# A graph network's diffusion with two standing float32r parts and streamed edge counts

### What is the reference?

```python
norm = dinv[row] * dinv[col]            # edges and one self loop per node, dinv = deg ** -0.5
t_norm = softmax(t, axis=0)             # 10 x 128
def step(h, _):
    h = segment_sum(norm[:, None] * h[row], col, num_segments=N)
    return (h, h)
_, hs = scan(step, x, None, length=9)
y = t_norm[0] * x + einsum('kf,knf->nf', t_norm[1:], hs)
out = relu(y @ init_weight + y @ root_weight + bias)
```

### What does the change do?

The counts are kept scaled by 2^-110 (`SMALL`), and the self loops are added to the saved copy in the early stage, not to `C` in the diffusion. In the diffusion the row parts are now stationary: two float32r parts of a source block, 128x128 each (one matrix holds both for the half-filled last block). The counts are the moving operand, 448 columns of one parity at a time, in seven products per part; odd columns are read in place as 32-bit words, even columns are first copied to float32r tiles. Of a source block's four ranges, VectorE copies two (448 columns each), and one ScalarE instruction of 896 columns copies the other two. The result of a step stands transposed (features x nodes), so it is multiplied and added in that form, turned back by TensorE in 25 transposes, and split again by ScalarE and VectorE straight from PSUM. The first and last six source blocks of a step are run range by range. The output product takes the transposed rows directly.

```diff
+                        e.activation(first.of(C, j), windows_in(j)[:, 1:, 0:WIN], ACT.Copy, scale=SMALL).then_inc(l0_counted, 1)
...
+                        e.activation(CT[i % 2], banks[:, 7, :].bitcast(BF16)[:, 0:QUAD * P], ACT.Copy, scale=LARGE, accum_out=indeg_in[:, q, b:b + 1]).then_inc(l1_evicted, 1)
...
+                e.wait_ge(adj_saved, PIECES_SAVED)
+                own = bass.AP(tensor=adj_rows.tensor, offset=0, ap=[[CW, P], [NP // 2 + P // 2, NB], [1, P // 2]])
+                e.dma_start(own, at(loops_at, [NB, P // 2])).then_inc(adj_saved, 16)
+                e.wait_ge(adj_saved, ADJ)
                 for g in range(2):
...
+                for b in range(NB):
+                    x = e.scalar_tensor_tensor(loops[:, b, :], identb, SMALL, C[:, b, b * P:(b + 1) * P], ALU.mult, ALU.add)
+                x.then_inc(loops_made, 1)
                 for b in range(NB):
                     e.tensor_reduce(odeg1[:, b:b + 1], C[:, b, :], AX_X, ALU.add)
...
+        HALFW = 448
+        RANGES = [(0, 2 * HALFW), (2 * HALFW, 2 * HALFW), (4 * HALFW, 2 * HALFW), (6 * HALFW, HALFW)]
+        TILES = 8
+        C_odd, C_even = counts[:, :].bitcast(F32R), counts[:, :].bitcast(BF16).rearrange("p (b d) -> p b d", d=NP)
+        T_even = rounded("counts_even", tiles_at, TILES * HALFW)
+        U_parts = rounded("u_parts", U_at, UW)
...
-                def loops(j):
-
-                    e.wait_ge(back[j].sem, back[j].at((48, 16, 32, 16, 16)[j]))
-                    for sb in PIECES[j]:
-                        for p, q in ((0, P),) if sb < LAST else ((0, HALF), (HALF, P)):
-                            own = C[p:q, sb, sb * P:sb * P + q - p]
-                            x = e.tensor_tensor(own, own, identb[p:q, p:q], ALU.add)
-                    x.then_inc(d_loops, 1)
...
+        LAG = 6
+        END = NB - LAG
+
+        def visits():
+
+            plan = []
+            for s in range(STEPS - 1):
+                order = SOURCES if s == 0 else tuple(range(NB))
+                if s:
+                    plan += [(s, sb, (r,)) for r in range(4) for sb in order[:LAG]]
+                plan += [(s, sb, (0, 1, 2, 3)) for sb in order[LAG if s else 0:END]]
+                plan += [(s, sb, (r,)) for r in range(4) for sb in order[END:]]
+            return plan
...
+            VISITS = visits()
+            PIECE = [(s, sb, r) for s, sb, ranges in VISITS for r in ranges]
+            FULL = 4 * NB
+            FIRST = [sum(len(v[2]) for v in VISITS[:i]) for i in range(len(VISITS))]
+            COUNT = len(PIECE)
+            AHEAD = 5
+            assert COUNT == FULL * (STEPS - 1)
+            paired = [len(ranges) == 4 for s, sb, ranges in VISITS for r in ranges]
+            by_act = lambda n: PIECE[n][2] < 2 if paired[n] else n % 2 == 0
+            evens = [sum(by_act(m) == by_act(n) for m in range(n + 1)) for n in range(COUNT)]
+            range_end = [FULL - LAG * (3 - r) for r in range(4)]
+            order_of = lambda s: SOURCES if s == 0 else tuple(range(NB))
...
+            TURNS = [(0, 0, 4, 0), (0, 4, 3, 1), (1, 7, 4, 2), (1, 11, 3, 3), (2, 14, 4, 4), (2, 18, 3, 7), (3, 21, 4, 6)]
+            NT = len(TURNS)
+            places = [range_end[0] + 1, range_end[0] + 3, range_end[1] + 1, range_end[1] + 3, FULL + 1, FULL + 3, FULL + 5]
+            turn_at = {FULL * s + place: (s, t) for s in range(STEPS - 2) for t, place in enumerate(places)}
...
+            def even_counts(e, n):
+
+                s, sb, r = PIECE[n]
+                if n >= TILES:
+                    piece_done(e, n - TILES)
+                if s == 0:
+                    ends.wait(e, sb)
+                into = tile(n)[:, 0:RANGES[3][1]] if r == 3 else tile(n)
+                return into, even_columns(sb, r)
...
+            def pe(e):
+                def matmuls(v):
+
+                    s, sb, ranges = VISITS[v]
+                    order = order_of(s)
+                    e.wait_ge(d_hi, NB * s + order.index(sb) + 1)
+                    e.wait_ge(d_split, NB * s + order.index(sb) + 1)
+                    if s == 0:
+                        ends.wait(e, sb)
+                    parts = 1 if sb == LAST else 2
+                    for j in range(parts):
+                        weight = U_parts[:, sb * 2 * D + j * D:sb * 2 * D + (j + 1) * D]
+                        start, stop = sb == order[0] and j == 0, sb == order[-1] and j == parts - 1
+                        for i, r in enumerate(ranges):
+                            n = FIRST[v] + i
+                            d0, w = RANGES[r]
+                            if start and s:
+                                e.wait_ge(d_summed, 4 * (s - 1) + r + 1)
+                                if 2 * r in freed:
+                                    e.wait_ge(d_split, NB * s + freed[2 * r])
+                            if r < 3:
+                                w0 = sb * NP // 2 + d0 // 2
+                                e.matmul(banks[:, 2 * r, 0:HALFW], weight, C_odd[:, w0:w0 + HALFW], start=start, stop=stop)
+                            if j == 0:
+                                e.wait_ge(d_even_act if by_act(n) else d_even_dve, evens[n])
+                            if r < 3:
+                                x = e.matmul(banks[:, 2 * r + 1, 0:HALFW], weight, tile(n), start=start, stop=stop)
+                            else:
+                                x = e.matmul(banks[:, 6, 0:w], weight, tile(n)[:, 0:w], start=start, stop=stop)
+                            if j == parts - 1:
+                                x.then_inc(d_mm, 1)
...
+                def turn(s, t):
+                    r, b0, n, bank = TURNS[t]
+                    e.wait_ge(d_summed, 4 * s + r + 1)
+                    if bank == 7 and s == 0:
+                        e.wait_ge(h_copied.sem, h_copied.at(len(PAIRS)))
+                    elif bank == 7:
+                        e.wait_ge(d_split, NB * s + b0 + n)
+                    for q in range(n):
+                        b = b0 + q
+                        c0 = b * P - RANGES[r][0]
+                        rows = P if b < LAST else HALF
+                        x = e.transpose(turned_in(bank, q, rows), turned_sum(r)[:, c0:c0 + rows], ident)
+                    x.then_inc(d_turned, 1)
...
+                def high(s, t):
+                    r, b0, n, bank = TURNS[t]
+                    e.wait_ge(d_turned, NT * s + t + 1)
+                    for q in range(n):
+                        b = b0 + q
+                        rows = P if b < LAST else HALF
+                        e.activation(u_part(b, 0, rows), turned_in(bank, q, rows), ACT.Copy, scale=rows_of(dinv2l, b, rows)[:, b:b + 1]).then_inc(d_hi, 1)
...
+                for n in range(-8, COUNT):
+                    m = n + AHEAD
+                    if 0 <= m < COUNT and paired[m] and PIECE[m][2] == 0:
+                        s, sb, r = PIECE[m]
+                        if m + 1 >= TILES:
+                            piece_done(e, m + 1 - TILES)
+                        if s == 0:
+                            ends.wait(e, sb)
+                        k = m % TILES * HALFW
+                        both = C_even[:, sb, 0:4 * HALFW].rearrange("p (i two) -> p i two", two=2)[:, :, 0]
+                        e.activation(T_even[:, k:k + 2 * HALFW], both, ACT.Copy).then_inc(d_even_act, 2)
+                    elif 0 <= m < COUNT and by_act(m) and not paired[m]:
+                        into, counts = even_counts(e, m)
+                        e.activation(into, counts, ACT.Copy).then_inc(d_even_act, 1)
+                    if n % 2 == 0 and (n + 8) // 2 < NB:
+                        high_first((n + 8) // 2)
+                    if n in pair_at:
+                        kept(pair_at[n])
+                    if n in turn_at:
+                        high(*turn_at[n])
...
+                def low(s, t):
+                    r, b0, n, bank = TURNS[t]
+                    e.wait_ge(d_turned, NT * s + t + 1)
+                    e.wait_ge(d_hi, NB * (s + 1) + b0 + n)
+                    for q in range(n):
+                        b = b0 + q
+                        rows = P if b < LAST else HALF
+                        e.scalar_tensor_tensor(u_part(b, 1, rows), turned_in(bank, q, rows), rows_of(dinv2l, b, rows)[:, b:b + 1], u_high(b, rows),
+                                               ALU.mult, ALU.subtract).then_inc(d_split, 1)
...
+                def summed(s, r):
+
+                    k = STEPS - 2 - s
+                    d0, w = RANGES[r]
+                    rows = turned_sum(r)
+                    piece_done(e, FULL * s + range_end[r] - 1)
+                    e.wait_ge(d_rows_in[r % 2], 16 * (2 * s + r // 2 + 1))
...
+                        two = rows.rearrange("p (i two) -> p i two", two=2)
+                        e.scalar_tensor_tensor(two[:, :, 1], two[:, :, 1], tn[:, k:k + 1], banks[:, 2 * r, 0:HALFW], ALU.mult, ALU.add)
```

(173 more changed lines are left out.)

370 lines of the change are left out of this document (157 added, 213 removed).

### What did one profiled run look like?

The page is one execution under the profiler, slowest core; times in us unless marked ns, Lnnn a source line. Parts: engine busy times, 40 slices in busy tenths (PEclk is TensorE's granted clock), DMA queues, the critical chain, the costliest instruction groups (busy, mean ns, idle before and its releaser), DMA issues.

```text
span 2890.5 us, 56948 instructions
## 1 busy us (share of the span) xinstructions
PE 2566.6 (89%) x15047; PEld 1904.8 (66%) x15146; DVE 1612.6 (56%) x6530; ACT 988.9 (34%) x4923; POOL 1419.4 (49%) x1668
## 2 busy tenths in 40 slices
PE   3877777885699999998999999887999999999998
PEld 2554655553599999985777777784666666666665
DVE  5655665885465556644656647486444444444432
ACT  3666766763233333332434424473000000000000
POOL 3777777200777777715777767313222222222210
PEclk9976665796555555559989859998999999999999
DMA  3233233312434434414444434254000000000011
GB/s 88 63 119 119 64 119 121 102 41 70 110 105 106 106 105 110 130 34 119 110 108 106 106 97 107 68 173 189 18 17 17 17 17 17 17 17 17 17 34 41
DMA packets 200221, 227.28 MB, mean 79 GB/s; under 512 B 63279, under 2 KB 163320, under 8 KB 199640
## 3 DMA queue, kind: packets, MB, share of 16 engines
q0 software_dynamic: 50176, 131.74, 16.9%
q1 hardware_dynamic: 138974, 86.45, 9.9%
q10 hardware_dynamic: 10746, 5.37, 0.6%
HBM read 183.92 MB, written 39.48 MB: 77 GB/s over the span
## 4 chain that ended last, share of the span: by engine, by line
PE 71%; issue 9%; DVE 6%; POOL 5%; DMA 4%; ACT 3%; ACTq 1%; DVEq 0%; SPq 0%; POOLq 0%
PE banks L2626 30%; PE banks L1712 5%; PE banks L1654 5%; PE banks L1713 5%; POOL arena L222 5%; PE banks L1715 3%; PE banks L1718 3%; PE banks L723 3%; PE banks L930 2%; PE banks L726 2%; DMA arena<-h_table,arena 2%; PE banks L1716 2%; PE banks L1670 1%; PE banks L750 1%; DMA arena<-gat_table,arena 1%
## 5 line engine op out<-in xcount | busy, mean ns | idle before, releaser
L2626 PE MATMUL banks<-arena 128*128 128x384 bf16 (+1 forms) x5475 | 879.8, 324 | 0.0
L2626 PEld LDWEIGHTS banks<-arena 128*128 128x128 bf16 x5475 | 535.7, 98 | 341.7
L222 POOL DMA_INDIRECT arena<-value_table,arena x392 | 398.6, 1017 | 306.0 <-DMA ed_table<-arena 186.9
L222 POOL DMA_INDIRECT arena<-gat_table,arena x392 | 394.5, 1006 | 206.8 <-issue 87.1
L222 POOL DMA_INDIRECT arena<-h_table,arena x392 | 375.1, 957 | 119.4 <-issue 85.9
L2609 POOL TENSOR_TENSOR arena<-arena 128x128 f32<-128x128 f32 x225 | 102.9, 457 | 647.3 <-DVE arena L2683 639.0
L2677 DVE TENSOR_REDUCE arena<-banks 128x128 f32<-128x384 f32 x225 | 125.3, 557 | 364.2 <-PE banks L2626 356.9
L2667 ACT ACTIVATE arena<-arena 128x128 bf16<-128x128 f32 (+1 forms) x200 | 61.9, 309 | 731.2 <-DVE arena L2683 731.2
L723 PE MATMUL banks<-arena 128*128 128x425 bf16 x392 | 198.2, 506 | 95.3 <-ACT arena L779 84.8
L726 PEld LDWEIGHTS banks<-arena 128*128 128x128 f32 x784 | 211.4, 294 | 76.2 <-issue 68.2
L1654 PE MATMUL banks<-arena 128*128 128x512 bf16 (+1 forms) x902 | 245.5, 365 | 13.8 <-issue 11.7
(11 more groups left out here) (295 smaller groups left out, 4477.3 us busy)
## 6 DMA issues: line engine op xcount, KB each, us to landing
adj_rows<-arena SPq DMA_DIRECT2D x5, 4000.0 KB
arena<-adj_rows SPq DMA_DIRECT2D x2, 7200.0 KB, 21.8
arena<-h_rows SPq DMA_DIRECT2D x225, 64.0 KB, 1.8
arena<-ed_table SPq DMA_DIRECT2D x784, 0.5 KB
arena<-h_table,arena POOLq DMA_INDIRECT x392
arena<-value_table,arena POOLq DMA_INDIRECT x392
arena<-gat_table,arena POOLq DMA_INDIRECT x392
arena<-adj_rows SPq DMA_DIRECT2D x2, 1600.0 KB, 6.3
```

The lines of the kernel that those rows point to most:

```text
L222: return e.indirect_dma_start(into, None, table, bass.IndirectOffsetOnAxis(ap=index.bitcast(U32), axis=0))
L2626: x = e.matmul(acc[:, 0:w], C[:, sb, db * P:(db + 1) * P], old[:, sb, 0:w], start=(sb == 0), stop=(sb == LAST))
```

### How long did it take before?

| what | us |
|---|---|
| median of 3 runs | 2878.16 |
| the profiled execution | 2892.24 |
| its span in the profile | 2890.5 |
| diffusion on the chain that ended last: first matmul (L2637) at | 1968.99 |
| last step's output product (L2534) at | 2880.83 |
| TensorE busy, share of the span | 89% |
| VectorE / ScalarE / GpSimd busy, share of the span | 56% / 34% / 49% |

### Did it help?

The kernel now needs 7.4% less time.

| | before | after |
|---|---|---|
| median of 10 runs, us | 2877.96 | 2667.65 |
| ratio of the means, 95% interval | | 0.9261, 0.9232 to 0.9290 |
| span of the profiled execution, us | 2890.5 | 2674.8 |
| first matmul of the diffusion at, us | 1968.99 | 1969.68 |
| from there to the end of the span, us | 921.5 | 705.1 |

The whole gain lies in the diffusion: 921.5 - 705.1 = 216.4 us, less 0.7 us of a later start, is the 215.7 us between the two spans. The prediction had 251 - 9 = 242 us.

A forecast was written before the change was run, and what follows sets the result against it. TensorE alone was taken to bound the diffusion: matmuls 576, transposes 43, turned input and output product 10 and waits 32 us gave 661 us, 251 less; 2878 - 251 + 9 = 2636, predicted as 2640 us, range 2585 to 2725.

The forecast's parts named there:

- the sum: Whole kernel: the old time less the diffusion's gain plus the early stage's addition, 2878 - 251 + 9 = 2636 us.
- The size of a matmul: Diffusion: one float32r pass at the bf16 rate, 187 ns per 448-column matmul, 64 us a step, 576 us.
- The rival of half the rate: Diffusion: float32r streams at half the bf16 rate, matmuls cost 576 us more, about 3212 us; slower overall had chance 0.09.
- The turn between steps: Diffusion, between steps: sum, transposes, scalings and subtractions stay exposed, about 4 us of TensorE waits a step, beside 43 us of transposes.
- Transposes: Diffusion: 25 float32 transposes in each of eight steps, at 213 ns each, add 43 us.
- The waits: Diffusion, between steps: TensorE waits 4 us in each of eight steps, 32 us.
- The early stage's 9 us: Early stage, VectorE: 25 new self-loop instructions of 347 ns ahead of the gapless count reductions add about 9 us.
- turned input and output product: Diffusion: turning the input and the output product together add 10 us of TensorE time.

### Why was the prediction right, and where it missed?

The forecast of 2640 us, in a range of 2585 to 2725, held the 2667.65 us that were measured. The main cause of the gain is the one named: the diffusion is bound by TensorE, and its 5625 matmuls of 384 bf16 columns at 160.4 ns, 902 us, became 3087 matmuls of 448 float32r columns at 204.5 ns, 631 us. With 256 columns in place of 448 in nearly all of them, a step fell from 74.5 to 51.2 us and the kernel to 2469 us; with 55% of the copies of the even counts left out a step took 74.3 us, and the kernel 2671.69 us, the same. So streamed columns set the stage, not the work that the change adds beside them. That the sum came as near as it did is in part luck, because its errors partly cancelled.

- **The size of a matmul was taken too small.** The prediction took float32r at the bf16 rate, 187 ns for 448 columns. It measured 204.5 ns, 9.5% more, and 3087 x 17.8 ns = 55 us. It is not the 188 ns load of the weights: with half the weight columns the load fell to 135 ns and the distance only by 1.5 ns. It is proportional to the columns: 117.2 ns for 256. With both operands read as bf16, still at one column every four bytes, it was 197.6 ns, and with neighbouring bf16 columns 189.0 ns. So about half of the excess comes with bf16 columns that lie four bytes apart, and most of the rest with float32r; whether of the weights or of the counts, no run shows. The Trainium skill, page "TensorE: Matmul & The Clock Gate", section "Wait — 56ns, not 53.3ns?", gives N / 2.4 GHz and about 2.5 ns from start to start of bf16 matmuls with N columns; worked out for 448 columns that is an estimate of 189.2 ns. The 189.0 ns of neighbouring bf16 columns in this loop agree with it; the 204.5 ns of float32r do not, nor do the bf16 matmuls of the kernel before, with 25 of 384 columns in 4.01 us, 160.4 ns each and 0.4 ns over the columns' time.
- **The rival of half the rate did not come.** At half the bf16 rate the kernel would have taken about 3212 us; the 0.4565 ns a column that ran are 1.095 times the bf16 kernel's 0.417 ns.
- **The turn between steps was taken too large.** Transposes were put at 213 ns, 43 us in all; in the chain four of them take 0.44 us, 110 ns each, 22 us for 25 in each of eight steps. The waits were put at 4 us a step, 32 us; TensorE idles for 1.0 us of 74.5, 8 us, of which 0.6 us a step is for a sum and 0.4 us for a count copy. That is all that the sums, scalings and copies left exposed with the first and last six source blocks run range by range; no run tests another order. These two give back 45 of the 55 us.
- **The end of the kernel was left out.** The sum let the last step end as before. The residual rows were loaded only after the first two groups of output products, which held VectorE, the count copies and TensorE. In a window of 9 us with that gap TensorE was busy for 2.35 us, and after it the granted clock was 0.50. With that load issued ahead of the wait, the last part of the kernel took 76.5 us, not 86.8 us: 10.3 us.
- **The early stage's 9 us came for another reason and did not last.** 25 self-loop instructions at 347 ns were to add 9 us. They took 5.1 us, but VectorE waited 11.0 us ahead of them for a store, and the sum of the degrees started 15.5 us later (13.1 to 16.2 us in the seven profiles of kernels with this early stage, against the one before). At the last layer norm the kernel was 9.9 us behind (1961.43 against 1951.53 us). The prediction then missed that the diffusion starts sooner after that norm, where the first matmul had waited for the self loops on VectorE: it came at 1969.68 us, 0.7 us behind and not 9. That is one execution; in the seven profiles it came at 1964.2 to 1975.4 us.

From the diffusion's first matmul to the end of the span, the sum stood for 661 us and the old end of 9.5 us, 670.5 us; it was 705.1 us, 34.6 us more. Matmuls +55, turn -45 and late rows +10 are 20 us of it. No run took the other 14 us apart. By the trace, 7.0 us are in the first step (81.4 us to the start of the next, against 74.4 us for a later one), where the 25 products that turn the input take 4.5 us and the first matmuls are 373 ns apart. About 4 us are 0.5 us that each of eight steps takes beyond its matmuls, transposes and waits. The remaining 3 us are at the end: without the late rows its chain of sums, products and stores takes 22 us beyond the last step's matmuls, and the sum had 10 us for turned input and output product and 9.5 us for the old end. Less the 8 us of the early stage that did not come, the diffusion's 35 us make the 26 us by which the gain between the spans, 216 us, fell short of 242.

### What carries over to other kernels?

When a matmul-bound stage is recast to stream fewer columns, price its new matmul from a trace of the very operand layout: here 448 columns cost 189 ns as neighbouring bf16, 198 ns as bf16 two elements apart and 204.5 ns as float32r words. Work beside TensorE that looks tight in a sum can still vanish when the order of the matmuls leaves it time: 55 other matmuls, 11 us, lie between the end of a step's first range and the next step, and TensorE waited for 1.0 us a step where 4 us had been estimated. A load queued behind an unrelated wait in SyncE's order, on the other hand, showed in full: 10.3 us, the clock that fell in the gap included.

### What was not expected of the hardware?

- After the gap near the end, at a granted clock of 0.50, the same float32r matmul took 373 ns, which is 448 columns at 1.2 GHz with nothing on top; the 9.5% shows only at the full clock. The Trainium skill's page "TensorE: Matmul & The Clock Gate", section "Wait — 56ns, not 53.3ns?", says of its 2.5 ns that they are a fixed cost of each matmul and show only at 2.4 GHz. The trace agrees on the clock, but the excess of float32r is not fixed: 17.8 ns for 448 columns and 10.5 ns for 256.
- With the same weights, 448 bf16 columns two elements apart streamed in 197.6 ns and neighbouring ones in 189.0 ns. The Trainium skill, page "SBUF — State Buffer", section "Door 1: The DMA port swizzle (why `[64,N]` ≈ `[32,N]`)", counts a step of up to 8 bf16 elements as free; for TensorE's moving operand the measurement differs from that, by 8.6 ns.
- With 256 columns a matmul, weight loads of 128x128 float32r lasted 194 ns while matmuls started every 117 ns, so here a load did not bound the distance between matmuls at its own length.
